# The order of masked and plain score units in the first half of an attention group

**Trace summary.** How to read it: one execution, slowest core, us unless ns; L and a number is a source line. 1 busy time by engine, 2 the same in 40 slices (tenths; PEclk the granted TensorE clock), 3 DMA queues, 4 the chain that set the end, 5 groups by cost and what they waited for, 6 DMA issues and landing times.

```text
span 1235.4 us, 22386 instructions
## 1 busy us (share of the span) xinstructions
PE 1210.9 (98%) x8011; PEld 851.6 (69%) x8016; DVE 818.0 (66%) x2273; ACT 612.6 (50%) x984; POOL 404.6 (33%) x627
## 2 busy tenths in 40 slices
PE   9999999999999999999999999999999999999999
PEld 7988888888888866444434444443436999888997
DVE  7665665666565488899999989999943444444441
ACT  6454352525162332677767767766776222333222
POOL 3243332424232424333233232333323223332223
PEclk9999999999999999999999999999999999999999
DMA  8020110202020374956655555564021111111100
GB/s 307 1 85 25 62 55 32 65 22 86 1 85 5 103 158 62 145 102 100 101 100 110 88 89 90 96 104 73 24 63 49 45 54 35 49 40 37 47 18 18
DMA packets 85942, 87.45 MB, mean 71 GB/s; under 512 B 16444, under 2 KB 68668, under 8 KB 85564
## 3 DMA queue, kind: packets, MB, share of 16 engines
q1 hardware_dynamic: 85832, 86.04, 32.0%
HBM read 51.75 MB, written 33.84 MB: 69 GB/s over the span
## 4 chain that ended last, share of the span: by engine, by line
PE 83%; DVE 10%; issue 3%; ACT 2%; POOL 1%; DMA 0%; POOLq 0%; SPq 0%; ACTq 0%; DVEq 0%
PE big L564 29%; PE bank L593 15%; PE bank L564 11%; PE bank L1903 9%; PE bank L1867 8%; PE big L1886 7%; DVE part_mx L1570 5%; DVE bank L1565 3%; PE bank L524 1%; ACT PT L1304 1%; DVE part_mx L1565 1%; PE bank L1911 1%; POOL gT_l L716 1%; PE bank L530 0%; DVE X L1486 0%
## 5 line engine op out<-in xcount | busy, mean ns | idle before, releaser
L1304 ACT ACTIVATE PT<-big 128x1024 f32<-128x1024 f32 (+3 forms) x384 | 293.3, 810 | 117.5 <-PE big L1886 116.1
L1570 DVE TENSOR_REDUCE part_mx<-bank 128x1 f32<-128x512 f32 (+2 forms) x460 | 291.0, 684 | 26.3 <-PE bank L1867 26.1
L629 ACT ACTIVATE silu<-big 128x512 f32<-128x512 f32 x127 | 76.1, 599 | 269.9 <-PE big L564 252.0
L1867 PE MATMUL bank<-K,Q 96*128 96x128 bf16 (+2 forms) x1280 | 204.0, 264 | 3.7 <-DVE part_mx L1565 1.2
L1086 POOL TENSOR_SCALAR_AFFINE_SELECT PT<-PT 128x256 f32<-128x256 f32 x256 | 103.8, 409 | 280.8 <-ACT PT L1304 276.1
L1867 PEld LDWEIGHTS bank<-K,Q 96*128 96x128 bf16 x1280 | 96.2, 97 | 144.2 <-DVE part_mx L1570 67.5
L1886 PE MATMUL big<-Q,K 99*128 99x512 bf16 (+3 forms) x768 | 187.8, 327 | 3.2 <-ACT PT L1304 3.1
L1903 PE MATMUL bank<-PT,Vg 128*32 128x512 f32 (+3 forms) x1536 | 164.1, 499 | 0.5 <-POOL PT L1086 0.2
L593 PE MATMUL bank<-wd_h,gT_h 128*128 128x256 f32 x512 | 147.2, 287 | 0.4 <-POOL gT_l L716 0.4
L593 PE MATMUL bank<-wd_h,gT_l 128*128 128x256 f32 x512 | 144.4, 282 | 0.0
L593 PE MATMUL bank<-wd_l,gT_h 128*128 128x256 f32 x512 | 144.2, 282 | 0.0
(11 more groups left out here) (248 smaller groups left out, 2201.7 us busy)
## 6 DMA issues: line engine op xcount, KB each, us to landing
Q<-q_parts SPq DMA_DIRECT2D x192, 64.0 KB, 4.6
K<-k_parts SPq DMA_DIRECT2D x96, 128.0 KB, 5.2
v_groups<-va SPq DMA_DIRECT2D x32, 256.0 KB, 2.5
Vg<-v_groups SPq DMA_DIRECT2D x16, 512.0 KB, 7.7
o_groups<-Osb SPq DMA_DIRECT2D x32, 256.0 KB, 2.6
o_in<-o_groups SPq DMA_DIRECT2D x128, 32.0 KB, 1.8
o_in<-o_sums SPq DMA_DIRECT2D x128, 32.0 KB, 1.8
X<-in_x SPq DMA_DIRECT2D x7, 512.0 KB, 9.7
```

The costliest lines, as they stand in the source:

```text
L629: act.activation(silu[:, j % 2, :], up_bank(f, c, j)[0], ACT.Silu).then_inc(f.silu_done.sem, 1)
L1304: act.activation(PT[:, h0:h0 + 2, 0:w], st[:, :, 0:w], ACT.Exp, scale=SCALE).then_inc(p_done.sem, 1)
L1570: dve.tensor_reduce(part_mx[:, g % 2, col:col + (nh - 1) * CT + 1:CT, slot], s, AX.X, ALU.max).then_inc(ring_free.sem, 1)
L1867: last = pe.matmul(s[:, j * nk * P:(j + 1) * nk * P], Q[g][0:PARTS, qt // CT, h0 + j, qt % CT * P:(qt % CT + 1) * P], K[g][0:PARTS, h0 + j ...
```

**Timings so far.**

- median of 3 runs: 1235.66 us
- profiled execution: its own time, its span: 1237.17 us, 1235.4 us
- busy share: TensorE, VectorE, ScalarE, GpSimd: 98%, 66%, 50%, 33%
- chain that ended last, by engine: TensorE 83%, VectorE 10%
- busy in 640 to 680 us (40 us, inside attention): TensorE, VectorE, ScalarE: 39.38, 36.30, 28.46 us
- granted TensorE clock in that stretch: 1.00

**Task.**

```python
x = x + 0.5 * ffn(layernorm(x), w_gate, w_up, w_down)      # x is 4 x 1024 x 256, hidden width 1024
x = x + attn(layernorm(x), w_q, w_k, w_v, w_o, gate, memories, memory_norms)
x = x + 0.5 * ffn(layernorm(x), w_gate, w_up, w_down)      # the same weights again

def attn(x, ...):
    q, k, v = x @ w_q.T, x @ w_k.T, x @ w_v.T
    mem_out = retrieve(elu(q) + 1, memories, memory_norms) # 4 memories, softmax over them
    scores = q_h @ k_h.T * 16 ** -0.5                      # 16 heads of width 16, causal
    local_out = softmax(where(causal, scores, -1e9)) @ v_h
    g = sigmoid(gate)
    return (g * mem_out + (1 - g) * local_out) @ w_o.T
```

**Modification.** Within the first half (query tiles 0 to 3) the units are reordered; the second half keeps its order. With M for a masked and p for a plain unit, the ten were `M M p M p p M p p p` and are `p M p M p M p M p p`. The units themselves, what is computed for each, and the tiles and banks are as before. As `timeline` reads `UNITS`, its order of steps is worked out anew.

```diff
@@ score_units()
         out += [(qt, h, 1, 0, 4, 0) for h in range(GH) if four]
         out += [(qt, h, 2, four, 2, 1) for h in range(0, GH, 2) if two]
         out += [(qt, 0, GH, four + two, 1, 2)] * one
-    return out
+    half = [u for u in out if u[0] < CT]
+    diag, rest = [u for u in half if u[5] == 3], [u for u in half if u[5] != 3]
+    apart = [u for pair in zip(rest, diag) for u in pair]
+    return apart + rest[len(diag):] + out[len(half):]
```

**Outcome.** New time over old: 0.9987, so close to no change.

| | before | after |
|---|---|---|
| median | 1235.66 us (21 runs, 1234.15 to 1238.01) | 1234.26 us (21 runs, 1233.21 to 1235.75) |
| ratio to before | | 0.9987, 95% interval 0.9981 to 0.9993 |
| profiled execution, its span | 1237.17, 1235.4 us | 1234.26, 1232.5 us |
| TensorE, VectorE busy in the span | 1210.9, 818.0 us | 1210.8, 816.9 us |

A forecast was written before the change was run, and what follows sets the result against it. It took TensorE and VectorE as almost level in attention, neither with slack to ignore the other's stalls. Fourteen turns x 0.38 = 5.3 us, less some loss, left about 4 us gain: 1231.6 us, range 1226 to 1237.5.

The forecast's parts named there:

- the early release: At the turn of the maxima, a plain unit in the half's first place frees the bank 0.38 us earlier.
- TensorE's stall of 0.53 us: TensorE's wait at the turn, about 0.53 us each in eleven groups, was to fall to about 0.15 us.
- the step from the stall to the end: Behind the turn, units arrive earlier and VectorE's 0.70 us starvation ends earlier; gain on both engines' path, 14 x 0.38 = 5.3 us.
- the masked units come later: Behind the turn, saturated VectorE and later masked units lose some of the 5.3 us, leaving about 4 us.
- The largest chance: For the whole kernel: 0.62 for faster by over 0.2%, against 0.25 for within 0.2%.
- The other side of the forecast: Re-dealt steps run the ring of three dry once more per group, 0.5 us in 14, about 1239 us; slower had 0.13.

**Why the prediction was right in its direction and wrong in its size.**

**The main cause of the outcome.** The score units whose maxima VectorE takes are plain (one reduction) or masked (four reductions that add the causal mask); after each half of a group's units TensorE turns the gathered maxima in a bank of the units' ring. For the second half's turn this is the bank of the next group's first unit, once VectorE has reduced it. In attention a group's length is VectorE's work and the idle time that the order of the steps leaves it, and the change alters neither by much: work of 25.37 us before and 25.31 after, idle time of 2.30 and 2.29 us, and 27.73 and 27.67 us for a group. The change lets this turn start 0.41 us earlier and puts one masked unit, which was reduced ahead of the turn, behind it, where VectorE runs without a pause; that costs 0.35 us. In both kernels one masked and one plain unit stand on VectorE between the unit whose bank the turn takes and the first unit behind the turn. VectorE's restart comes 2.19 us behind the start of the turn in one (655.13 to 657.32) and 2.18 in the other (652.36 to 654.54), so it idles 0.70 and 0.69 us. The restart hangs on the turn, as TensorE makes transposed scores and a value product between the turn and the next unit: that unit starts 1.76 us behind the turn in both (656.89 and 654.12).

**The start of the turn alone doesn't set the time.** With the steps of TensorE kept in their old order, the first three units as plain, masked, masked, and the other seven as before the change, the turn was as early as in the changed kernel, and the idle time fell to 0.24 us, a group to 27.32 us and the kernel to 1229.37 us. With masked, plain, plain first and then masked, masked, plain, masked and three plain, the turn was as late as before the change, the idle time rose to 1.10 us, a group to 28.12 us and the kernel to 1241.18 us. In both the restart came 2.18 us behind the start of the turn, and VectorE was busy for 25.36 to 25.41 us of a group. What had changed was VectorE's queue in between, and with it the units that are left for behind the turn: as many masked ones as before the change in the fast order, one more in the slow one.

**Right: the early release.** The prediction gave the turn 0.38 us from the plain unit's earlier release of its bank, and the stretch ahead of the turn shortened by 0.41 us. Fourteen turns stand beside a next first half. It expected TensorE's stall of 0.53 us at each to fall to about 0.15; at the turn looked at some 0.13 us is left.

**Wrong: the step from the stall to the end.** It said that the units behind the turn arrive earlier, that VectorE's idle time therefore ends earlier, and that the gain stands on the path of both engines. The idle time ended earlier and also began earlier, as the first unit that VectorE had to reduce ahead of it was now a plain one; it lasted as long. The prediction saw that the masked units come later in a stretch where VectorE is saturated, and took off some 1.3 of 5.3 us for it, without working it out; the trace shows 14 x 0.35 = 4.9 us. Its own figures held this: with 1.0 us for a masked and 0.62 for a plain unit, the moved one costs 0.38 us, all that the early release gives. It forecast 1231.6 us, 4 us faster, and the kernel took 1234.26: inside the range of 1226 to 1237.5 us, but that range also held the time of no change at all, and a gain of 1.4 us is a third of the forecast. As far as the groups show it, the direction came out right by the 0.06 us of each group that the last section accounts for, a difference which the prediction didn't have: that part was luck. The largest chance, 0.62, was on a gain of over 0.2%, and the gain was 0.13%, where it gave 0.25.

**The other side of the forecast** was that a re-dealt order of TensorE's steps would run the ring of banks dry once more per group, for 0.5 us. TensorE does wait once more per group, for 0.21 us, 7.6 us behind the turn, but it is the order of the units that brings this wait: it stands there with the old order of the steps too, and not with plain, masked, masked first. With the changed units in the old order of steps the kernel took 1234.03 us, with the same 12.34 and 15.33 us between the turns as the changed kernel. The new order of steps shows no part in the outcome.

**What stays open.** 14 x 0.06 us gives 0.8 of the 1.4 us, a little below the interval of 0.9 to 2.3. Where the rest lies isn't shown: groups 0 and 1 take their first units during the stages ahead of attention, where the mask is added by TensorE, and their order changed as well. Single traces don't settle it: the first turn comes at 459.35 us before and 458.84 after, but at 456.96 with the changed units in the old order of steps. There is a hint: with a plain unit first, 0.6 to 0.9 us is left over in all three kernels beyond what the groups gain (1.4 - 0.8, 1.7 - 0.8, 6.3 - 5.7), and with a masked one first nothing is (5.5 - 5.5); but the intervals are as wide as that.

The Trainium skill, "Perfetto Trace Analysis", section "Identifying the Most-Contended Engine", holds that occupancy is a fair measure for VectorE, while the matmul busy share is not one of how close TensorE is to its limit. The traces here agree: TensorE shows 27.11 busy us in a group of 27.73 us, and yet the same work, with 27.10 busy us, fitted into 27.32 us; VectorE's 25.3 to 25.4 us and its four gaps account for all but 0.07 us of the group looked at in each kernel.

**What to carry to other kernels.**

When an engine is busy for nine tenths of a stretch, price a reordering by what it does to that engine's idle time, place by place, and not by the stall that it takes from another engine. Work that is moved from ahead of a wait to behind it takes its own length out of the gain, unless it fills a gap there. Put the long items where they cover the consumer's next gap: a short unit first, to free the buffer early, and then the long ones to bridge the wait (here plain, masked, masked; 0.53% less time than before).

**What the runs showed of the hardware.**

A masked unit is longer by its end than by its start. VectorE's timeline of the kernel before:

```profile
653.98 0.29 DVE L1565 CUSTOM_DVE_ANT_0 bank<-bank,mask_f 128x128 f32<-128x128 f32 x1
...
654.93 0.14 DVE L1565 DVE_READ_ACCUMULATOR2_ANT part_mx<- 128x1 f32 x1
654.93 0.33 DVE L1565 CUSTOM_DVE_ANT_0 bank<-bank,mask_f 128x128 f32<-128x128 f32 x1
...
655.93 0.69 DVE L1570 TENSOR_REDUCE part_mx<-bank 128x4 f32<-128x512 f32 x1
```

And of the kernel after:

```profile
651.62 0.68 DVE L1573 TENSOR_REDUCE part_mx<-bank 128x4 f32<-128x512 f32 x1
652.22 0.29 DVE L1568 CUSTOM_DVE_ANT_0 bank<-bank,mask_f 128x128 f32<-128x128 f32 x1
```

In the kernel before, the first masked unit of a half began at 653.98 us, the next unit began at 654.93, 0.95 us later, and its own last result was written at 655.07, 1.09 us later, by a separate instruction of 0.14 us that reads the accumulator. A plain unit in the kernel after took 0.60 us to the next start and 0.68 us to its end (651.62, 652.22, 652.30). In both the turn started 0.06 us behind that end. So the early release was worth 1.09 - 0.68 = 0.41 us, while the unit that was moved costs VectorE 0.95 - 0.60 = 0.35 us, and the 0.06 us between them are what each group keeps.

VectorE's work in a group fell by as much (25.37 to 25.31 us), and the rows show why. The second masked unit, straight behind the first, took 1.00 us to the next start (654.93 to 655.93), against 0.95 for the first. An order without such a pair in its first half (after) has 25.31 us of VectorE work in a group, one with one pair (before; masked, plain, plain, masked, masked) 25.37 and 25.36 us, and one with two (plain and then three masked) 25.41 us.

The Trainium skill, "VectorE: DVE Perf Modes", section "Two Vector instructions with no wait between them", says that an operation which also writes out its accumulator is two instructions; the rows show both, and what the second adds to the release of a bank.
